# A two-sequence attention and FFN block: opening by tile, causal masks first in 32-row tiles, value rows centred once, new order of all engines and banks

### What does this kernel compute?

```python
h = layer_norm(layernorm(x))
k, q, v = (pattention(h, K, V) for K, V in ((kK, kV), (qK, qV), (vK, vV)))   # 128 rows each
o = causal_sdpa(heads(q), heads(k), heads(v))                               # 16 heads, T = 256
y1 = pattention(o, pK, pV) + layernorm(x)                                   # 128 rows
y2 = pattention(layer_norm(y1), fK, fV) + y1                                # 512 rows
x2 = x + layernorm(y2)
u = relu(layernorm(x2) @ Wq1.T + b1) @ Wq2.T + b2      # Wq: weights quantised to -1, 0, 1
out = x2 + layernorm(u)
```

### What does the change do?

1. The opening works tile by tile. Norm, transposes, logits and the copies of `kq_high` and `kq_low` are done for each tile, with k and q of a tile in one bank. The strips are stacked by twelve DMAs of half the size in place of six, the high ones issued by ScalarE. `row` of tile 0 waits for tile 0's strips only. The first sequence is B.
2. The mask is written first (`start` is with the mask, ahead of the wait for the strips), by sixteen matmuls with K = 32 and 128 or 64 columns in place of four with K = 128 and 512 or 256. The masks are built on 32 partitions and spread by three DMAs.
3. `pV` and `fV` are centred once (`v_means`, `v_means_scale`, `centre_V`); the centrings `proj_ln` and `mix_centre` of every tile go.
4. The clears of `v_head` move ahead of the masks on GpSimd. `fill_opening` and most `fill`s go. All orders of pieces and the bank table are new.

```diff
             def row(s, u):
                 t, js = ROW_QUADS[u]
-                pe.wait_ge(s.stacked, 16 * STACKS)
                 keys = (t + 1) * P
+                pe.wait_ge(masks_spread, 16 * (G - 1))
+                for g in range(G):
+                    await_bank(s, f"row{u}", g)
+                causal([bank_of(s, f"row{u}", g)[:].rearrange("p (a b) -> p a b", a=len(js))[:, :, t * P:keys]
+                        for g in range(G)], 0)
+                for earlier in range(t + 1):
+                    pe.wait_ge(s.stacked[earlier], 16 * STACKS)
                 for n, j in enumerate(js):
                     for g in range(G):
-                        if n == 0:
-                            await_bank(s, f"row{u}", g)
                         strip = s.strips[STRIP * g:STRIP * (g + 1), j]
-                        mm(bank_of(s, f"row{u}", g)[:, n * keys:(n + 1) * keys], strip[:, 1, t * P:(t + 1) * P],
-                           strip[:, 0, 0:keys], start=n == 0, stop=False, skip_group_check=True)
-                pe.wait_ge(*pool_prep.at("row_mask"))
-                for g in range(G):
-                    heads = bank_of(s, f"row{u}", g)[:].rearrange("p (a b) -> p a b", a=len(js))
-                    mm(heads[:, :, t * P:keys], ident_bf[:], row_mask[:, 0:len(js), :],
-                       start=False, stop=True, skip_group_check=True).then_inc(*s.pe_row.done(f"row{u}_{g}"))
+                        last = mm(bank_of(s, f"row{u}", g)[:, n * keys:(n + 1) * keys], strip[:, 1, tile(t)],
+                                  strip[:, 0, 0:keys], start=False, stop=j == js[-1], skip_group_check=True)
+                        if j == js[-1]:
+                            last.then_inc(*s.pe_row.done(f"row{u}_{g}"))
+            def causal(heads, which):
+                for i in range(G):
+                    for g in range(G):
+                        at = slice(STRIP * g, STRIP * (g + 1))
+                        unit = ident_bf[at, at].unsqueeze(1).broadcast_to([STRIP, heads[g].shape[1], STRIP])
+                        mm(heads[g][:, :, STRIP * i:STRIP * (i + 1)], masks[at, which, i, :], unit,
+                           start=i == 0, stop=False, skip_group_check=True)
...
+            def stack_low(s, t, i):
                 sp.wait_ge(*(dve_prep, act_prep)[s.n].at(f"strips_q{s.n}"))
+                sp.wait_ge(*s.dve_low.at(f"low{t}"))
+                parts = (slice(1, 3), slice(0, 4, 3))[i]
+                sp.dma_start(s.strips[1 + i::SLOTS, :, :, t * P:(t + 1) * P].bitcast(F32),
+                             s.kq_parts[:, parts, t * P:(t + 1) * P].bitcast(F32)).then_inc(s.stacked[t], 16)
...
+            def centre_V(i):
+                pool.wait_ge(*pool_means.at("nmean"))
+                a, n = ((0, 1), (1, KC))[i]
+                nc.gpsimd.tensor_tensor(pfV_sb[:, a:a + n, :], pfV_sb[:, a:a + n, :],
+                                        pfV_nmean[:, a:a + n].unsqueeze(2).broadcast_to([P, n, C]), ALU.add)\
+                    .then_inc(*pool_V[i].done("centred"))
...
             def mix_ln_T(s, t):
-                pe.wait_ge(*s.dve_tail[t].at("ln"))
+                pe.wait_ge(*s.dve_tail[t].at("y"))
...
             in_order([
-                (make_ident,), (make_eps_group, A), (make_eps_group, B), (make_row_mask,), (make_col_mask,),
-                (qkv_rstd, A), (qkv_rstd, B), (clear_v, A), (quantize, 0), (clear_v, B), (x1_rstd, A), (quantize, 1),
...
+                (make_ident,), (clear_v, B), (clear_v, A), (make_eps,), (make_ident_bf,), (make_row_mask,), (make_col_mask,),
+                (qkv_rstd, B), (qkv_rstd, A), (x1_rstd, B), (keep_x1, B, 0), (keep_x1, B, 1), (x1_rstd, A),
...
             in_order([
-                (warm,), (fill_opening, A), (qkv_ln_T, A), (qkv_ln_T, B), (qkv_logits, A, 0), (qkv_logits, A, 1),
...
+                (warm,), (qkv_ln_T, B, 0), (qkv_ln_T, B, 1), (qkv_logits, B, 0), (qkv_ln_T, A, 0), (qkv_ln_T, A, 1),
+                (qkv_logits, B, 1), (qkv_logits, A, 0), (qkv_logits, A, 1), (fill, "fill0", 2), (kq_T, B, 0),
+                (fill, "fill1", 2), (kq, B, 0), (kq_T, B, 1), (v_prob_T, B), (kq, B, 1), (v, B), (row, B, 0),
```

More of the change, by code:

```diff
@@ L221, in sequence, with by_tile @@
-            s.act_q = track("act_q", ["exp0", "exp1", "prob_T", "high"])
-            s.act_v = track("act_v", ["exp0", "exp1"])
+            def by_tile(step):
+                return [f"{step}{t}" for t in range(NT)]
+            quads = [f"{u}_{g}" for u in range(3) for g in range(G)]
+            s.pe_h = track("pe_h", by_tile("T"))
+            s.pe_qkv = track("pe_qkv", by_tile("logits"))
+            s.pe_kq_T = track("pe_kq_T", by_tile("T"))
+            s.pe_kq = track("pe_kq", by_tile("out"))
@@ new lines, in sequence @@
+            s.pe_v = track("pe_v", ["prob_T", "v"])
+            s.dve_stats = track("dve_stats", by_tile("stats"))
+            s.dve_mv = track("dve_mv", by_tile("mv"))
+            s.dve_ln = track("dve_ln", by_tile("ln"))
+            s.dve_nmax = track("dve_nmax", by_tile("max"))
+            s.dve_bias = track("dve_bias", by_tile("bias"))
+            s.dve_rsum = track("dve_rsum", by_tile("rsum"))
+            s.dve_prob = track("dve_prob", ["k0", "q0", "k1", "q1"])
+            s.dve_low = track("dve_low", by_tile("low"))
@@ L223, in sequence @@
+            s.dve_v = track("dve_v", ["rsum", "prob_T", "v0", "v1"])
+            s.act_h = track("act_h", by_tile("T"))
+            s.act_exp = [track(f"act_exp{t}_", ["q", "k", "v"]) for t in range(NT)]
+            s.act_kq_T = track("act_kq_T", by_tile("T"))
+            s.act_high = track("act_high", by_tile("high"))
+            s.pool_ln = track("pool_ln", ["var", "rstd"])
             s.pool_x1 = track("pool_x1", ["var", "rstd", "x1_0", "x1_1"])
-            s.pool_ln = track("pool_ln", ["var", "rstd"])
@@ L225, in sequence @@
-            quads = [f"{u}_{g}" for u in range(3) for g in range(G)]
+            s.pool_v = track("pool_v", ["zero", "one"])
             s.pe_row = track("pe_row", [f"row{at}" for at in quads])
-            s.pe_max = track("pe_max", ["max_T0", "max_T1"])
+            s.pe_max = track("pe_max", by_tile("max_T"))
             s.dve_row = track("dve_row", [f"max{at}" for at in quads])
-            s.act_max = track("act_max", ["max_T0", "max_T1"])
+            s.act_max = track("act_max", by_tile("max_T"))
@@ L232, in sequence @@
             s.act_col = track("act_col", [f"exp{at}" for at in quads])
[L233 to L241, removed]
+            s.act_pv = track("act_pv", by_tile("out"))
+            s.pe_tail = [track(f"pe_tail{t}_", PE_TAIL) for t in range(NT)]
+            s.dve_tail = [track(f"dve_tail{t}_", DVE_TAIL) for t in range(NT)]
+            s.act_tail = [track(f"act_tail{t}_", ACT_TAIL) for t in range(NT)]
             s.pool_tail = [track(f"pool_tail{t}_", ["rstd", "mix_rstd", "z_rstd", "u_rstd"]) for t in range(NT)]
             s.x_loaded = sem(f"x_loaded{n}")
-            s.stacked = sem(f"stacked{n}")
-            s.max_moved = [sem(f"max_moved{h}_{n}") for h in range(2)]
+            s.stacked = [sem(f"stacked{t}_{n}") for t in range(NT)]
+            s.max_moved = [sem(f"max_moved{t}_{n}") for t in range(NT)]
             s.stored = sem(f"stored{n}")
@@ L250, in build_block @@
         STACKS = 3
-        BANKS = (A.a, A.b, A.c, A.d, B.a, B.b, B.c, B.d)
+        BANKS = [bank(f"bank_{i}") for i in range(8)]
         USES = [
[L253 to L273, removed]
@@ L291, in user_before, with last_reader @@
                     return owner, name, banks.index(at)
-            return (A, B)[at // 4], "abcd"[at % 4], 0
+            return None, "", 0
+        def last_reader(s, name, g):
+            if name.startswith("row"):
+                return s.dve_row.at(f"max{name[3:]}_{g}")
+            if name.startswith("col"):
+                return s.act_col.at(f"exp{name[3:]}_{g}")
+            if name == "sums":
+                return dve_thr.at("thr")
+            if name == "v_T":
+                return s.dve_v.at("prob_T")
+            if name == "v":
+                return s.dve_v.at("v1")
+            step, t = name.split(":")
+            tail = {"act": s.act_tail, "dve": s.dve_tail}
+            t = int(t)
+            return {"h_T": lambda: s.act_h.at(f"T{t}"),
+                    "qkv": lambda: s.act_exp[t].at("v"),
+                    "kq_T": lambda: s.act_kq_T.at(f"T{t}"),
+                    "kq": lambda: s.dve_low.at(f"low{t}"),
+                    "max_T": lambda: s.act_max.at(f"max_T{t}"),
+                    "pv": lambda: s.act_pv.at(f"out{t}"),
+                    "att_T": lambda: s.dve_tail[t].at("o"),
+                    "o_T": lambda: s.act_tail[t].at("o_T"),
+                    "logits": lambda: s.act_tail[t].at("exp"),
+                    "prob_T": lambda: s.dve_tail[t].at("prob_T"),
+                    "out": lambda: s.dve_tail[t].at("y"),
+                    "ln_T": lambda: s.act_tail[t].at("lnT"),
```

(112 more changed lines are left out.)

527 lines of the change are left out of this document (269 added, 258 removed).

### What does the profiler show before the change?

The page is one execution under the profiler, slowest core; times in us unless marked ns, Lnnn a source line. Parts: engine busy times, 40 slices in busy tenths (PEclk is TensorE's granted clock), DMA queues, the critical chain, the costliest instruction groups (busy, mean ns, idle before and its releaser), DMA issues.

```text
span 74.2 us, 1906 instructions; the slowest of 8 cores (73.5 to 74.2 us)
## 1 busy us (share of the span) xinstructions
PE 66.9 (90%) x674; PEld 50.8 (68%) x674; DVE 52.1 (70%) x169; ACT 42.7 (58%) x125; POOL 31.9 (43%) x55
## 2 busy tenths in 40 slices
PE   4999997589999999999998999999988999999970
PEld 4997585378477735768764765775756689999960
DVE  0192588995899984809889654538899997758470
ACT  3944199996301019697239479975565587339200
POOL 5878300000999899988000330021021734435230
PEclk9999999999999999999999999999999999999999
DMA  0979750038040620000000000000000000000201
GB/s 7 253 97 330 258 67 13 0 123 301 18 141 0 215 72 4 9 0 9 9 0 0 4 0 9 0 0 0 0 0 0 0 0 9 0 4 0 70 25 46
DMA packets 3481, 3.89 MB, mean 52 GB/s; under 512 B 464, under 2 KB 2832, under 8 KB 3472
## 3 DMA queue, kind: packets, MB, share of 16 engines
q1 hardware_dynamic: 3328, 3.64, 17.3%
q10 hardware_dynamic: 144, 0.13, 0.5%
HBM read 1.90 MB, written 0.26 MB: 29 GB/s over the span
## 4 chain that ended last, share of the span: by engine, by line
PE 44%; DVE 34%; ACT 11%; issue 5%; POOLq 1%; POOL 1%; DVEq 0%
DVE a_nmax L681 16%; PE bank_d L833 6%; ACT probs L521 5%; PE bank_a L826 3%; PE bank_a L981 3%; ACT q_exp L491 3%; DVE m_nmax L728 2%; ACT m_exp L548 2%; PE bank_c L1062 2%; PE bank_d L1062 1%; DVE q_nmax L628 1%; PE bank_d L1044 1%; PE bank_b L981 1%; PE bank_c L930 1%; PE bank_d L930 1%
## 5 line engine op out<-in xcount | busy, mean ns | idle before, releaser
L435 POOL TENSOR_TENSOR p_rstd<-p_mv,power 128x1 f32<-128x1 f32 x4 | 2.4, 608 | 14.5 <-DVE p_mv L720 14.5
L425 POOL TENSOR_SCALAR W_neg<-W_sb,W_nthr 128x512 f32<-128x512 f32 x2 | 4.0, 2011 | 10.4 <-DVE W_nthr L606 10.4
L681 DVE TENSOR_REDUCE a_nmax<-bank_c 128x2 f32<-128x512 f32 (+1 forms) x7 | 4.8, 683 | 1.3 <-PE bank_c L935 1.2
L833 PE MATMUL bank_d<-ones 128*128 128x128 f32 x20 | 4.6, 429 | 1.0 <-DVE ones L594 1.0
L833 PEld LDWEIGHTS bank_d<-ones 128*128 128x128 f32 x20 | 4.3, 331 | 1.0 <-DVE ones L594 1.0
L445 POOL TENSOR_TENSOR z_rstd<-z_mv,power 128x1 f32<-128x1 f32 x4 | 2.2, 548 | 6.1 <-DVE z_mv L773 6.1
L681 DVE TENSOR_REDUCE a_nmax<-bank_b 128x2 f32<-128x512 f32 (+1 forms) x7 | 4.6, 678 | 0.0
L843 PE MATMUL bank_a<-ones 128*128 128x128 f32 x24 | 3.6, 279 | 1.0 <-DVE kq_parts L660 1.0
L521 ACT ACTIVATE probs<-bank_d 128x512 f32<-128x512 f32 x7 | 4.0, 594 | 0.6 <-PE bank_c L954 0.6
L521 ACT ACTIVATE probs<-bank_a 128x512 f32<-128x512 f32 x6 | 3.6, 597 | 1.1 <-PE bank_a L963 1.1
L981 PE MATMUL bank_a<-probs,v_head 128*32 128x128 f32 x128 | 4.1, 275 | 0.1
(11 more groups left out here) (260 smaller groups left out, 230.6 us busy)
## 6 DMA issues: line engine op xcount, KB each, us to landing
strips<-kq_parts SPq DMA_DIRECT2D x6, 256.0 KB, 2.6
W_sb<-in_W SPq DMA_DIRECT2D x1, 512.0 KB, 6.7
pfV_sb<-in_pfV SPq DMA_DIRECT2D x1, 320.0 KB, 7.2
pfKT_sb<-in_pfKT SPq DMA_DIRECT2D x1, 256.0 KB, 6.2
out<-x_out SPq DMA_DIRECT2D x4, 64.0 KB, 1.6
KT_sb<-in_KT SPq DMA_DIRECT2D x1, 192.0 KB, 3.2
V_sb<-in_V SPq DMA_DIRECT2D x1, 192.0 KB, 5.3
x_in<-in_x SPq DMA_DIRECT2D x1, 128.0 KB, 2.6
```

Source lines behind the costliest of these rows:

```text
L425: nc.gpsimd.tensor_scalar(W_neg[:, i, :], W_sb[:, i, :], W_nthr[:, i:i + 1], 1.0, ALU.is_lt, ALU.mult)\
L435: nc.gpsimd.tensor_tensor(s.p_rstd[:, t:t + 1], s.p_mv[:, t, 1:2], power[:, 0:1], ALU.pow)\
L681: nc.vector.tensor_reduce(s.a_nmax[:, t, g, js[0]:js[-1] + 1], bank_of(s, f"row{u}", g)[:].rearrange("p (a b) -> p a b", a=len(js)), axis= ...
L833: mm(A.d[:, 0:P], ones[:], ones[:], start=True, stop=True)
```

### How fast was the old version?

| | value |
|---|---|
| time, median of 3 runs | 75.92 us (75.9 to 75.92) |
| span of the profiled execution, slowest core | 74.2 us (all cores: 73.5 to 74.2) |
| granted TensorE clock | 1.000 (0.998 on one core) |
| PE busy | 66.9 us (90%), 674 matmuls |
| DVE busy | 52.1 us (70%), 169 instructions |
| ACT busy | 42.7 us (58%), 125 instructions |
| POOL busy | 31.9 us (43%), 55 instructions |
| chain that ended last | PE 44%, DVE 34%, ACT 11%, issue 5% |

### What did the forecast say?

The prediction took opening latency to bound the kernel until 18.9 us and nearly full TensorE after it. Opening 1.0, masks 2.0 and centrings 0.5 us off 75.9 gave 72.4 us, range 70.2 to 75.2.

### What happened to the run time?

New time over old: 1.084, so slower.

The changed kernel took 82.47 us (median of 4 runs, 82.07 to 82.89) against 75.92 us before: 1.084 times as long, 95% interval 1.082 to 1.087.

A forecast was written before the change was run, and what follows sets the result against it.

The forecast's parts named there:

- First scores at 16.5 to 17 us: Opening by tile: first score matmuls move from 18.90 to 16.5 to 17 us, gain about 2 us, 1.0 us counted.
- The 2.8 us ahead of them: Opening before the first score matmul at 18.90 us: about 2.8 us pass in stacking and waiting for both tiles.
- Mask groups at 0.5 us each: Causal masks as sixteen small matmuls: ten groups fall from 7.8 to 5 us, gain 2.8 us, 2 us counted.
- TensorE nearly full: From 18.9 us on: TensorE busy 4.87 and 4.95 of 5 us, so removed work shortens the span almost one for one.
- Eight centrings dropped: Centrings on VectorE, 283 ns each, 2.3 us together: dropping them counted as 0.5 us, since TensorE bounds most there.
- The way to a slower kernel: Small masks save nothing, GpSimd clears delay the first rstd, TensorE idles or clocks lower: about 77 us, slower chance 0.10.

### Why was the prediction wrong?

The main cause of the 6.5 us is TensorE's clock. The change takes away work that held it at its full level, the causal masks on all 128 rows and 20 of the 24 extra matmuls on `ones` behind the warm-up, and puts small tiles with K = 32 in the masks' place; the clock then stands at half for 22 to 31 us of each core's span (mean granted clock 0.861 to 0.810). The number that shows it: with 31 full-array matmuls put among the scores, the new kernel's cores that kept the clock had spans of 73.2 to 74.1 us, against 76.8 to 81.1 us without them and 73.3 to 74.2 us before. With the same 31 on 32 rows each the kernel took 91.2 us. Each of the two parts costs clock by itself: the old kernel with nothing but the small mask tiles took 81.17 us, and without its 24 extra matmuls it fell to half clock on six of eight cores.

**First scores at 16.5 to 17 us, a gain of about 2 us, of which 1.0 was to remain.** They started earlier than forecast: at 15.9 to 16.1 us by core, against 18.1 to 18.8 before. The 2.8 us ahead of them in the old kernel were read as stacking and waiting; its chain of waits has TensorE at work there without a break from 16.55 us on:

```profile
16.55 0.44 PE bank_a L826 x2
...
18.32 0.58 PE bank_d L878 x2
```

So part of the gain is that TensorE's own work moved behind the first scores. None of it reached the end: the clock fell at 16.1 us on the slowest core, right behind 2 us in which TensorE worked 0.46 us while it waited for the strips, and with that gap filled by six matmuls the clock fell 3 us later and the time was the same, 82.45 us. What the opening is worth by itself wasn't measured.

**Mask groups at 0.5 us each, 2.8 us saved.** At full clock they cost 0.34 us (512 columns) and 0.23 us (256), so ten groups cost 6 x 0.34 + 4 x 0.23 = 3.0 us in place of 7.8, 4.8 us saved. This term was too low as TensorE time and wrong as span: with the tiles alone put into the old kernel it took 81.17 us, 7% more, since VectorE's maxima set the pace from 20 to 26 us (6.00 us busy of 6) and TensorE, with less to do (4.95 us busy in place of 5.57), lost the clock. At half clock a group took 0.61 us.

**TensorE nearly full, so that work taken from it shortens the span almost one for one.** This is the step that failed, and in the sum the clock stood at nothing. TensorE's busy time of 4.87 and 4.95 us in two stretches of 5 us was read as work that bounds. Part of that work kept the clock: the full masks and, ahead of and among the first scores, 18 extra matmuls. Taking it away lengthened the kernel by 6.5 us. When the saving was paid back as 31 extra matmuls, core 7 had 63.9 us of busy TensorE against 66.9 on the same core before, and a span of 73.4 against 74.2 us: 3.0 us less work shortened the path by 0.8 us, where the prediction counted on 3.5.

**Eight centrings dropped, 0.5 us.** No run isolates them. The trace shows the price in the new place, 0.81 us on VectorE once and 1.4 us on GpSimd, for eight of 0.28 us taken away; VectorE's busy sum as a whole didn't fall (52.1 us before, 52.2 after).

**The way to a slower kernel.** A lower clock without the extra matmuls was named last, with others in one sentence, and the whole was priced at 77 us and given a chance of 0.10. The mechanism was the one that came, and both the price and the chance were too small. It could have been priced from the profile before: TensorE is about 90% busy there, so each 10 us at half clock add several microseconds, and the attention stage lasts some 25. Over the changed kernel's 32 core executions each 10 us at half clock went with 3.4 us of span. The same sentence of the prediction feared that clearing `v_head` first on GpSimd would hold up the first `rstd`, a factor of the norms. It did, as the chain of waits runs through GpSimd until `q_rstd` ends at 8.18 us, where it ended at 5.99 before; but the scores still came earlier. It also feared that the tiles would save nothing; at full clock they saved more than forecast.

What stays open: what the change is worth at full clock without more extra matmuls. A line through span against time at half clock, over the same 32 core executions, reaches 69.9 us at none; that is an estimate beyond all measured points (20 to 31 us at half), and no run came near it. Taking the 3.5 us that the 31 extra matmuls hold on one core's chain of waits off its span of 73.4 us gives an estimate of the same size, if no other wait took their place. With full masks in the changed kernel, three cores at full clock took 76.4 to 76.8 us, so the rest of the change without the tiles didn't gain there. How it splits between order, opening and removed extra matmuls wasn't separated.

### What carries over to other kernels?

Before work is taken from TensorE in a kernel that runs at full clock, ask which matmuls keep it there. Here extra matmuls on the whole array did, the same on a quarter of it didn't, and a stretch drawn as busy held no clock. If the neighbouring stage is paced by another engine, a shorter matmul there brings nothing and may cost the clock of all that follows; price that case with the durations at half clock. Compare the granted clock of every core ahead of any other reading, and try each part of a many-part change alone.

### What did the runs show of the hardware?

- Stretches made up for the most part of matmuls with K = 32 or 32 output rows did not get the full clock back, though they followed each other without a gap: 42 us with TensorE recorded busy throughout stayed at 0.50 with 32-row extra matmuls, and 12 us in the changed kernel did. The same number of extra matmuls on 128 rows in the same places kept the clock at 1.00 on most cores. The Trainium skill (TensorE: Matmul & The Clock Gate, section on the HAM clock gate) ties the gate to how busy TensorE has been; by that alone these stretches would have risen to full clock, and the measurement decides against it.
- Once lost, the clock can be found again by cores of the same program at very different times: in the changed kernel it was back for good at about 41 us on core 1 and at about 50 us on cores 3 and 7, and the spans were 77.6 and 80.7 us.
- Sixteen bf16 mask tiles in four row groups took 0.34 us at full clock and 0.61 us at half, the sixteen strip matmuls of `col` 0.60 us in the kernel before, 0.45 to 0.49 us where the new kernel had full clock, and mostly 0.85 to 0.87 us at half.
- A third level, 0.81, was granted for most of the span on six of eight cores in the old kernel without its extra matmuls; a 128x128 matmul of its last stage took 308 ns there and 275 ns at full clock. The Trainium skill (TensorE: Matmul & The Clock Gate, the same section) describes a current limit that takes a whole die to 13/16 (0.8125) of the clock once three of its cores run dense matmuls. The number agrees. The rest doesn't fit here: cores 4 and 5 stood at 0.81 while 6 and 7 of the same die were at 1.00 from 40 us on, and this kernel had less TensorE work than before. No run here shows what set it off.
- DMAs of half the size, for one tile instead of two, took as long to land as the whole ones: 2.6 us for 128 KB on SyncE's queue, as for 256 KB before (2.2 us on ScalarE's).
